# Reordering the front stage of a gated attention and expert block: load order, transpose layout, merged wrap copies, layernorm in halves

### What does this kernel compute?

```python
def attention(k, v, q, ssm_kernel, D, head_dim):       # head_dim 8, H = 16 heads
    kv = jnp.einsum('bhil,bhjl->bijhl', k_, v_)
    kv_f = jnp.fft.rfft(kv, n=2 * L)
    y = jnp.fft.irfft(kv_f * jnp.fft.rfft(ssm_kernel, n=2 * L), n=2 * L)[..., :L]
    out = y + kv * D[None, None, None, :, None]
    return jnp.einsum('bijhl,bhil->bjhl', out, q_)      # reshaped to (B, 128, L)

x = x + jnp.tanh(g_xattn[0]) * attention(ctx, ctx, layernorm(x), ssm_kernel, D, 8)
x = x + jnp.tanh(g_ffn[0]) * experts(layernorm(x), router_w, gate_w, up_w, down_w)
# experts: each row goes to the expert of the largest sigmoid(x @ router_w),
#          h = silu(x @ gate_w[e]) * (x @ up_w[e]);  out = (h @ down_w[e]) * probability
```

### Which lines change?

- Loads: context and x are the first four loads on SyncE's queue. The convolution kernel and its skip term move to ScalarE's queue, ahead of the gates and the router weights; ScalarE also issues the store of the padded kernel, once VectorE has filled it. The Toeplitz load on SyncE still waits for that store.
- The two tanh gates are made on ScalarE before anything else, where they stood behind the q copies, and the extra Sqrt that followed them is gone.
- The transposes write each batch with a stride of four elements in PSUM, so that batch is innermost there, and the copies to kT and qT read PSUM in order and write four batches side by side.
- A wrap copy treats both position blocks at once (4 copies for each of kT and qT, instead of 8), and waits for two transposed pieces.
- The first layernorm runs in two halves of four batches: VectorE makes the k wraps, then both halves' statistics, then both halves' reciprocals and shifts. Per half VectorE normalises 1 batch and ScalarE 3 (before: 5 and 3 of all 8).
- TensorE makes the q transposes ahead of the convolution of head 0 (before: behind it).

```diff
--- before.py
+++ after.py
@@ -233,7 +233,7 @@
 
         half = B // 2
         HIGH_FIRST = 8
-        Q_DVE = 5
+        Q_DVE = 1
         CONSTS = 8
 
         block = stack.enter_context(nc.Block())
@@ -265,15 +265,10 @@
 
         @block.sync
         def _(sp):
-            sp.dma_start(conv_k[:, :], conv_kernel).then_inc(conv_in, 16)
-            sp.dma_start(skip[:, :], conv_skip.rearrange("(h o) -> h o", o=1)).then_inc(conv_in, 16)
             for i in range(2):
                 sp.dma_start(cs[:, i * half:(i + 1) * half],
                              ctx.rearrange("b c l -> c b l")[:, i * half:(i + 1) * half]).then_inc(ctx_in[i], 16)
 
-            sp.wait_ge(kpad_full, 2)
-            sp.wait_ge(kpad_zero, 1)
-            sp.dma_start(kpad_dram, kpad[:, :]).then_inc(kpad_out, 16)
             for i in range(2):
                 sp.dma_start(xs[:, i * half:(i + 1) * half], x.rearrange("b c l -> c b l")[:, i * half:(i + 1) * half]
                              ).then_inc(x_in[i], 16)
@@ -329,7 +324,7 @@
             count(turn_row[:, :, :], [[P, 2], [2 * P, TURNS]], base=2 * P)
 
 
-            pool.wait_ge(kT_around, 8)
+            pool.wait_ge(kT_around, 4)
             with pool.Fori(0, H // TR) as t:
                 for u in range(TR):
                     h = t * TR + u
@@ -389,34 +384,39 @@
 
         @block.scalar
         def _(act):
-            act.dma_start(wr[:, :, :], router_w.rearrange("(p k) e -> p k e", k=KD)).then_inc(wr_in, 16)
+            act.dma_start(conv_k[:, :], conv_kernel).then_inc(conv_in, 16)
+            act.dma_start(skip[:, :], conv_skip.rearrange("(h o) -> h o", o=1)).then_inc(conv_in, 16)
             act.dma_start(gates[:, 0:1], g_xattn.partition_broadcast(P)).then_inc(gates_in, 16)
             act.dma_start(gates[:, 1:2], g_ffn.partition_broadcast(P)).then_inc(gates_in, 16)
+            act.dma_start(wr[:, :, :], router_w.rearrange("(p k) e -> p k e", k=KD)).then_inc(wr_in, 16)
+
+            act.wait_ge(kpad_full, 2)
+            act.wait_ge(kpad_zero, 1)
+            act.dma_start(kpad_dram, kpad[:, :]).then_inc(kpad_out, 16)
+            act.wait_ge(gates_in, 32)
+            nc.scalar.activation(tanhs[:, :], gates[:, :], ACT.Tanh).then_inc(tanh_made, 1)
+
             def copy_turned(src, dst, turned, made):
 
                 for i, n in enumerate((0, 2, 1, 3)):
                     a, b0 = n // 2, (n % 2) * half
                     act.wait_ge(turned, i + 1)
-                    nc.scalar.activation(dst[:, :, a, LEFT:LEFT + D, b0:b0 + half].rearrange("p h d b -> p b h d"),
-                                         bank[src + n][:, :].rearrange("p (b h d) -> p b h d", b=half, d=D),
+                    nc.scalar.activation(dst[:, :, a, LEFT:LEFT + D, b0:b0 + half],
+                                         bank[src + n][:, :].rearrange("p (h d b) -> p h d b", d=D, b=half),
                                          ACT.Copy).then_inc(made, 1)
 
-            def root(n):
-                act.wait_ge(ln_step, n + 1)
-                nc.scalar.activation(std[:, n, :], std[:, n, :], ACT.Sqrt).then_inc(std_made, 1)
+            def root(n, i, b0, b1):
+                act.wait_ge(ln_step, i + 1)
+                nc.scalar.activation(std[:, n, b0:b1], std[:, n, b0:b1], ACT.Sqrt).then_inc(std_made, 1)
 
             copy_turned(0, kT, k_turned, kT_made)
-            root(0)
-
-            act.wait_ge(shift_made, 1)
-            for b in range(Q_DVE, B):
-                nc.scalar.activation(in_time_blocks(qn[:, b, :], True), in_time_blocks(xs[:, b, :]), ACT.Identity,
-                                     scale=rstd[:, 0, b:b + 1], bias=shift[:, b:b + 1]).then_inc(q_made_act, 1)
+            for i in range(2):
+                root(0, i, i * half, i * half + half)
+                act.wait_ge(shift_made, i + 1)
+                for b in range(i * half + Q_DVE, i * half + half):
+                    nc.scalar.activation(in_time_blocks(qn[:, b, :], True), in_time_blocks(xs[:, b, :]), ACT.Identity,
+                                         scale=rstd[:, 0, b:b + 1], bias=shift[:, b:b + 1]).then_inc(q_made_act, 1)
             copy_turned(4, qT, q_turned, qT_made)
-            act.wait_ge(gates_in, 32)
-            nc.scalar.activation(tanhs[:, :], gates[:, :], ACT.Tanh).then_inc(tanh_made, 1)
-
-            nc.scalar.activation(spare[:, :], std[:, 0, 0:1], ACT.Sqrt)
 
             def high(q):
 
@@ -447,7 +447,7 @@
                 nc.scalar.activation(x2T[:, 2 * n:2 * n + 2].rearrange("p b k c -> p (b k c)"), bank[n][:, :],
                                      ACT.Copy).then_inc(x2T_made, 1)
             high(HIGH_FIRST)
-            root(1)
+            root(1, 2, 0, B)
             act.wait_ge(z_made, 1)
             nc.scalar.activation(enz[:, :, :], z[:, :, :], ACT.Exp, scale=-1.0).then_inc(enz_made, 1)
 
@@ -518,46 +518,52 @@
 
             def around(dst, made, around_made, i):
 
-                n = (0, 2, 1, 3)[i]
-                a, b0 = n // 2, (n % 2) * half
-                dve.wait_ge(made, i + 1)
+                b0 = i * half
+                dve.wait_ge(made, 2 * i + 2)
                 for to, start, channels in ((0, D, LEFT), (LEFT + D, LEFT, RIGHT)):
-                    nc.vector.tensor_copy(dst[:, :, a, to:to + channels, b0:b0 + half],
-                                          dst[:, :, a, start:start + channels, b0:b0 + half]).then_inc(around_made, 1)
-
-            def statistics(n, rows):
-
-                for b in range(B):
-                    if n == 0 and b % half == 0:
-                        around(kT, kT_made, kT_around, b // 2)
-                        around(kT, kT_made, kT_around, b // 2 + 1)
-                        dve.wait_ge(x_in[b // half], 16)
+                    nc.vector.tensor_copy(
+                        dst[:, :, :, to:to + channels, b0:b0 + half].rearrange("p h a d b -> p (h a) d b"),
+                        dst[:, :, :, start:start + channels, b0:b0 + half].rearrange("p h a d b -> p (h a) d b")
+                    ).then_inc(around_made, 1)
+
+            def statistics(n, rows, b0, b1):
+
+                for b in range(b0, b1):
                     ins = nc.vector.bn_stats(stats[:, n, b, :], rows[:, b, 0:L])
                 link(ins)
-                for b in range(B):
+                for b in range(b0, b1):
                     ins = nc.vector.bn_aggr(mv[:, n, b, :], stats[:, n, b, :])
                 link(ins)
-                nc.vector.tensor_scalar(std[:, n, :], mv[:, n, :, 1], EPS, None, ALU.add).then_inc(ln_step, 1)
-                dve.wait_ge(std_made, n + 1)
-                link(nc.vector.reciprocal(rstd[:, n, :], std[:, n, :]))
-
-
-            statistics(0, xs)
-            nc.vector.scalar_tensor_tensor(out=shift[:, :], in0=mv[:, 0, :, 0], scalar=-1.0, in1=rstd[:, 0, :],
-                                           op0=ALU.mult, op1=ALU.mult).then_inc(shift_made, 1)
-            for b in range(Q_DVE):
-                nc.vector.tensor_scalar(in_time_blocks(qn[:, b, :], True), in_time_blocks(xs[:, b, :]),
-                                        mv[:, 0, b, 0:1], rstd[:, 0, b:b + 1],
-                                        ALU.subtract, ALU.mult).then_inc(q_made, 1)
+                nc.vector.tensor_scalar(std[:, n, b0:b1], mv[:, n, b0:b1, 1], EPS, None, ALU.add).then_inc(ln_step, 1)
+
+            def inverse(n, i, b0, b1):
+                dve.wait_ge(std_made, i + 1)
+                link(nc.vector.reciprocal(rstd[:, n, b0:b1], std[:, n, b0:b1]))
+
+            for i in range(2):
+                around(kT, kT_made, kT_around, i)
+            for i in range(2):
+                dve.wait_ge(x_in[i], 16)
+                statistics(0, xs, i * half, i * half + half)
+            for i in range(2):
+                b0, b1 = i * half, i * half + half
+                inverse(0, i, b0, b1)
+                nc.vector.scalar_tensor_tensor(out=shift[:, b0:b1], in0=mv[:, 0, b0:b1, 0], scalar=-1.0,
+                                               in1=rstd[:, 0, b0:b1], op0=ALU.mult, op1=ALU.mult
+                                               ).then_inc(shift_made, 1)
+                for b in range(b0, b0 + Q_DVE):
+                    nc.vector.tensor_scalar(in_time_blocks(qn[:, b, :], True), in_time_blocks(xs[:, b, :]),
+                                            mv[:, 0, b, 0:1], rstd[:, 0, b:b + 1],
+                                            ALU.subtract, ALU.mult).then_inc(q_made, 1)
 
             dve.wait_ge(colsum_done, 1)
             for k in range(KD):
                 nc.vector.scalar_tensor_tensor(out=wrc[:, k, :], in0=bank[3][:, 0:E], scalar=-1.0 / L,
                                                in1=wr[:, k, :], op0=ALU.mult, op1=ALU.add).then_inc(wrc_made, 1)
 
-            for i in range(4):
+            for i in range(2):
                 around(qT, qT_made, qT_around, i)
-            dve.wait_ge(qT_around, 8)
+            dve.wait_ge(qT_around, 4)
```

(15 more changed lines are left out.)

### What did one profiled run look like?

One profiled execution on the slowest core, in us unless ns is written; L12 is line 12 of the kernel. 1 busy time (PEld: TensorE's weight loads), 2 busy tenths in 40 slices (PEclk: granted clock), 3 DMA queues, 4 the chain that ended last, 5 costly groups with the idle time before them and its releaser, 6 DMA issues.

```text
span 169.1 us, 2310 instructions
## 1 busy us (share of the span) xinstructions
PE 127.8 (76%) x582; PEld 75.6 (45%) x583; DVE 125.3 (74%) x216; ACT 82.9 (49%) x108; POOL 82.6 (49%) x83
## 2 busy tenths in 40 slices
PE   0169690997877868893991695789999999998940
PEld 0155260553323324333990342247666666665520
DVE  0059978689999999996968784469999974553330
ACT  3093379959278020091267990456677732323110
POOL 6007975089757689179706217500555544221021
PEclk9996997599999999998799579599999999999998
DMA  2899999999930000000000432310121211201010
GB/s 30 303 300 345 403 413 407 414 408 409 409 143 4 0 0 0 0 0 0 0 6 0 150 101 63 65 31 0 46 55 32 61 62 38 62 4 34 26 35 3
DMA packets 10315, 20.55 MB, mean 122 GB/s; under 512 B 1469, under 2 KB 6624, under 8 KB 10304
## 3 DMA queue, kind: packets, MB, share of 16 engines
q1 hardware_dynamic: 8816, 17.88, 28.8%
q0 software_dynamic: 1056, 2.51, 5.4%
q10 hardware_dynamic: 432, 0.01, 0.1%
HBM read 18.26 MB, written 2.53 MB: 123 GB/s over the span
## 4 chain that ended last, share of the span: by engine, by line
DVE 28%; issue 28%; PE 20%; POOL 8%; DMA 6%; ACT 6%; DVEq 1%; SPq 0%; POOLq 0%
PE banks L888 7%; DVE att L582 7%; DVE ring L570 6%; POOL out_dram L363 5%; DMA xcs<-in_ctx_dram 3%; PE banks L765 3%; POOL xcs L354 3%; DVE att L549 3%; DMA xcs<-rows_dram,fetch 2%; DVE ring L573 2%; ACT qT L400 2%; PE banks L823 2%; DVE stats L535 2%; DVE store_w L691 1%; ACT kT L400 1%
## 5 line engine op out<-in xcount | busy, mean ns | idle before, releaser
L888 PE MATMUL banks<-store_w,ring 128*128 x264 | 48.0, 332 | 2.9 <-DVE ring L695 1.1
L340 POOL TENSOR_TENSOR ring<-kT 128x440 f32 x32 | 34.1, 1093 | 24.2 <-PE banks L799 14.0
L432 ACT ACTIVATE store_w<-store_w 128x1024 f16<-128x1024 f32 x24 | 24.4, 1048 | 22.5 <-PE banks L799 22.5
L888 PEld LDWEIGHTS banks<-store_w,ring 128*128 128x128 f16 x264 | 25.2, 99 | 20.1 <-issue 6.4
L582 DVE TENSOR_REDUCE att<-ring 128x1024 f32 (+1 forms) x16 | 30.8, 1932 | 0.0
L363 POOL DMA_INDIRECT out_dram<-ring,store x11 | 11.1, 1005 | 35.0 <-DVE ring L717 35.0
L348 POOL TENSOR_TENSOR store_w<-store_w 128x1024 f16<-128x1024 f32 x10 | 21.1, 2141 | 11.3 <-ACT store_w L432 11.3
L797 PE MATMUL banks<-ring,store_w 128*128 128x416 f32 x32 | 15.9, 579 | 11.4 <-DVE ring L573 11.4
L437 ACT ACTIVATE store_w<-store_w x24 | 23.1, 1041 | 0.0
L354 POOL DMA_INDIRECT xcs<-rows_dram,fetch x11 | 13.8, 1251 | 11.6 <-DVE miss L672 6.6
L691 DVE TENSOR_TENSOR store_w<-store_w 128x1024 f16<-128x1024 f32 x14 | 17.0, 1219 | 0.0
(11 more groups left out here) (115 smaller groups left out, 158.6 us busy)
## 6 DMA issues: line engine op xcount, KB each, us to landing
store_w<-in_L_ffn_gate_w_dram SPq DMA_DIRECT2D x8, 512.0 KB, 13.8
store_w<-in_L_ffn_up_w_dram SPq DMA_DIRECT2D x8, 512.0 KB, 14.4
store_w<-in_L_ffn_down_w_dram SPq DMA_DIRECT2D x8, 512.0 KB, 14.9
store_w<-kpad_dram SPq DMA_DIRECT2D x4, 512.0 KB, 6.0
rows_dram<-ring SPq DMA_DIRECT2D x1, 1036.0 KB, 5.4
xcs<-in_ctx_dram SPq DMA_DIRECT2D x2, 512.0 KB, 6.2
xcs<-in_x_dram SPq DMA_DIRECT2D x2, 512.0 KB, 5.9
xcs<-rows_dram,fetch POOLq DMA_INDIRECT x11, 3.3
```

The costliest lines, as they stand in the source:

```text
L340: nc.gpsimd.tensor_tensor(kv[:, u, a].rearrange("p (r n) -> p r n", r=APART), strided(k, 0, [(0, APART), (1, FIRSTS * B)]), strided(k, 0, ...
L432: nc.scalar.activation(part(q, 0), whole(q), ACT.Copy).then_inc(high_made, 1)
L888: mm = nc.tensor.matmul(out, x_parts[:, x_low, k * P:k * P + P], w.rearrange("p o n -> p (o n)"), start=first, stop=(k == chunks - 1 and x ...
```

### How long did it take before?

| | |
|---|---|
| time, median of 3 runs | 169.63 us (166.28 to 172.95) |
| span of the profiled execution | 169.1 us |
| PE (TensorE matmul) busy | 127.8 us, 76% |
| PEld (TensorE weight load) busy | 75.6 us, 45% |
| DVE (VectorE) busy | 125.3 us, 74% |
| ACT (ScalarE) busy | 82.9 us, 49% |
| POOL (GpSimd) busy | 82.6 us, 49% |
| DMA | 20.55 MB, mean 122 GB/s |

### What happened to the run time?

| | before | after |
|---|---|---|
| time, median of 4 runs each | 169.56 us (166.28 to 172.95) | 168.78 us (168.32 to 169.13) |
| span of the profiled execution | 169.1 us | 167.4 us |
| DVE busy | 125.3 us | 120.6 us |
| ACT busy | 82.9 us | 78.0 us |
| PE busy | 127.8 us | 128.3 us |

The medians differ by 0.5%. Read either way there is no sign of the 2.7% gain that was forecast.

A forecast was written before the change was run, and what follows sets the result against it. One serial chain was taken to lead to the attention loop, which VectorE paces. Savings of 4.6 us, less about 1 for the convolution, plus about 1 of waits, were summed as 4.5: 165.1 us, range 162.5 to 168.3.

The forecast's parts named there:

- "about 1 us" at the first product: First convolution following the q transposes on TensorE: may hold the first product back by about 1 us.
- almost no difference: Up to the normalising: earlier context and shorter k copies offset by VectorE's earlier work; normalising still begins near 16.9 us.
- The rival that the forecast named: Kernel row and gates land late behind 2 MB, delaying ScalarE's k copies and Toeplitz load: about 173.5 us; slower, chance 0.05.
- 1.2 were forecast: Normalising: two rounds of three batches on ScalarE need about 3.3 us instead of 4.43, 1.2 us saved.
- 2.2 us saved were forecast: Four q copies: about 2.4 us instead of 3.98, and shorter waits for transposes; about 2.2 us saved.
- about as forecast (1.4 saved against 1.2): Wraps behind the q copies: one merged pair takes about 0.9 us where 2.1 lay; 1.2 us saved.
- about 1 us was forecast to go: Products' 1.8 us wait for TensorE in the loop: about 1 us may go, as TensorE idles less before it.
- 4.6 were forecast: Chain behind the start of normalising: savings on normalising, q copies and wraps, together 4.6 us.
- the other terms of the forecast: Terms besides the convolution's delay: 4.6 us from normalising, copies and wraps, about 1 us from products' waits for TensorE.
- earlier by about as much: Attention loop to program end: a start some microseconds earlier ends the program about as much earlier, since later stages wait.

### Why the forecast of 165.1 us was wrong

The main cause of the missing gain is the move of head 0's convolution behind the q transposes. With that one part undone the kernel took 162.92 us instead of 168.97, and 169.19 before the change. The forecast had seen the move and priced it, with no working, at "about 1 us" at the first product; that is the step that failed. It cost 2.6 us at the first product, VectorE's multiplication by qT for the first head (24.54 against 27.17 us), and 3.7 us at the third (28.78 against 32.45), from where VectorE sets the pace: from the start of the third product to the end of the loop it took 44.7 to 44.9 us in all eight traces. Against a second trace of the changed kernel the cost was 2.1 and 3.2 us. The price had left out the low clock behind the idle time and the wait of the second product.

1. How the cost arises. In the changed kernel TensorE has nothing to do from about 16.9 to 20.0 us, since the q transposes wait for normalised rows; before the change the convolution lay just there. Without it TensorE idles, and the stretches from 18 to 22 and from 22 to 26 us were granted 0.62 and 0.53 of the full clock, that is, mostly the lower level of 1.2 GHz. Eight transposes took 1.94 us instead of 1.07, and the first convolution, now on the path, 3.2 instead of 2.3 us from its start to its end. Three more dummy matmuls (their results are not used) in the idle time brought the clock back to 1.00 and the third product forward by 1.8 us (1.3 us against a second trace of the changed kernel). The other 1.9 us are the order: two convolutions must now follow the transposes before the second product, and even at the full clock VectorE waited for them, 0.76 and 0.88 us.

   The Trainium skill, in "TensorE: Matmul & The Clock Gate", section "HAM oscillation — how this bites in real kernels", says that idle gaps between bursts let the array fall back to the half clock, so that each next burst starts there. The traces agree: 0.62 behind the idle time, and 1.00 when dummy matmuls fill it.

2. Up to the normalising the forecast expected almost no difference. The normalising began at 18.25 us instead of 16.94, 1.3 us late. The rival that the forecast named had partly come true: the last gate landed 7.27 us after its issue, beside 2 MB of inputs, and ScalarE, waiting for it to make the tanh, left the k transposes, which ran from 5.61 to 9.05 us, uncopied until 9.83. With the tanh back behind the q copies the normalising began at 16.33 us. Alone that moved the first product by only 1.06 us, since the first convolution then ran longer at the low clock (4.1 us instead of 3.2), with a time of 166.09 us (163.29 to 168.10); with the convolution also put back it moved it by 1.30 us, and the time was 162.00 us.

3. The normalising, now on ScalarE in two rounds of three batches, took 3.7 us instead of 4.43: 0.7 saved, where 1.2 were forecast. The rounds took 1.58 us each, as reckoned, but lay 0.5 us apart. ScalarE makes the square root of the second half only behind its first round, at 19.74 us, and VectorE, by then idle for 0.59 us, waits for it with the second half's reciprocal and shift. The forecast had counted the shift between the rounds, but not the root.

4. For the four q copies, shorter and with shorter waits for transposes, 2.2 us saved were forecast. From the end of the normalising to the end of the last copy it took 2.7 us instead of 4.7: 2.0 saved. The copies themselves are as short as reckoned, and two of them waited 0.3 us each for slow transposes; at the full clock all four took 2.03 us from the first start to the last end.

5. The wrap copies of qT ended 0.7 us behind the last q copy instead of 2.1, about as forecast (1.4 saved against 1.2).

6. Of the wait of the third product for TensorE, 1.79 us before, about 1 us was forecast to go, as TensorE would idle less before it. All of it went: before, TensorE had idled 3.92 us and then ran at a granted clock of 0.50 from 30 to 34 us, after it was 1.00. But the wait was partly an accident of the one trace of before. In a second trace of that kernel the wait was 0.53 us and the third product stood at 33.42 us instead of 34.31.

Points 2 to 5 made qT ready 2.8 us earlier (25.4 against 28.17) where 4.6 were forecast; the convolution then took most of that back, and the third product came 1.86 us earlier where 4.5 were forecast. With the convolution alone put back it came 5.5 us earlier, against 5.6 for the other terms of the forecast (4.6 and 1; less 1 for the convolution that makes 4.6, not the 4.5 that it wrote). That they fit together is partly luck: the normalising began 1.2 us late, and the copies and the third product's wait made up for it with 2.8 us saved instead of 2.2 and 1.8 instead of 1. Against the second trace of the kernel before it came 4.6 us earlier.

The step from the loop to the end, "earlier by about as much", held in the pair of traces (1.86 us at the third product, 1.7 in the span). It holds less well in the medians, which moved by 0.8 and, in a repetition, by 0.2 us: the kernel before spread from 165.4 to 172.9 us in all, and the part behind the loop took from 88.0 to 90.9 us in eight traces of the six kernels. So of the 6.05 us that the convolution's place is worth in the medians, the traces, whose spans differ by 5.8 us, show 3.6 by the end of the loop (77.22 against 73.63 us); the other 2.2 lie behind it, in the first gather (2.95 us instead of 3.81) and the first expert's products (2.77 instead of 4.08, at a granted clock of 1.00 instead of 0.66). No part of the change touches these stages, and two traces of the kernel before differ there by as much, so their cause stays open. Against a second trace of the changed kernel, whose loop ended at 76.70 us, the two shares are 3.1 and 0.7. Whether the changed kernel is a little faster than before, as the medians have it, or slower, as the lowest runs have it (167.2 us against 165.4), is within this spread and was not settled.

### What carries over to other kernels?

Before work is moved behind a wait, look at what that wait leaves idle: here a convolution that had filled TensorE's idle time for nothing went onto the critical path, and the idle time it left also cost the clock of the work behind it. An in-order engine that does a small thing "first" takes on the landing time of that thing's load; put such work where the load has surely landed, or where the engine is idle. When a chain's links are shortened, reckon where the chain will wait next, for each consumer in turn: here the second product waited as well as the first.

### What did the runs show of the hardware?

- Small loads landed later with more in flight. The skip term, 64 bytes, landed 3.0 us after its issue before the change and 4.7 us after it; the second gate, 0.5 KB, 5.0 and 7.3 us. Before, they shared the DMA engines with 1 MB of context at first, after with 2 MB of context and x. The Trainium skill, in "DMA: Bandwidth & Descriptors", section "Queues, rings and completion order", says that each DMA engine takes turns between the queues that have work for it. The later landings are in keeping with that. But what stands ahead of them in their queue changed too (the skip term moved to ScalarE's queue, and the gates now stand behind the 16 KB kernel instead of the 8 KB router weights), and no run tells the two apart.
- The low clock does not come at the same place in every execution. In a second trace of the changed kernel the first eight transposes took 1.06 us and only the second eight 1.94, with granted clocks of 0.94 from 18 to 22 us and 0.64 from 22 to 26.
- Behind the loop the first gather and the first expert's products took 8.1 us together in one trace of the kernel before and 5.7 in another, where the third product started only 0.9 us earlier. The products ran at a granted clock of 0.67 in the one and 1.00 in the other.
